# Norm chains cut into steps between other VectorE work, and feed-forward tokens normed one tile ahead

**Profile.** The page is one execution under the profiler, slowest core; times in us unless marked ns, Lnnn a source line. Parts: engine busy times, 40 slices in busy tenths (PEclk is TensorE's granted clock), DMA queues, the critical chain, the costliest instruction groups (busy, mean ns, idle before and its releaser), DMA issues. The chain is left out here.

```text
span 1163.1 us, 26777 instructions
## 1 busy us (share of the span) xinstructions
PE 964.5 (83%) x10797; PEld 633.9 (54%) x10798; DVE 651.2 (56%) x1589; ACT 385.5 (33%) x664; POOL 250.3 (22%) x228
## 2 busy tenths in 40 slices
PE   6388999999858688778989888999974799999992
PEld 4145666666622233445666565666664566666661
DVE  3547777677744547678687686876445322222220
ACT  1135555554303124334444343443211122222220
POOL 1110401010000002221212121210000255555552
PEclk9769999999959889889999898999955899999997
DMA  7210000000000000000000000000066033333334
GB/s 270 90 32 2 4 3 3 2 3 3 2 1 1 0 1 1 1 1 2 2 2 2 2 2 2 2 2 2 2 251 229 23 58 60 54 59 59 54 59 111
DMA packets 25730, 42.34 MB, mean 36 GB/s; under 512 B 6003, under 2 KB 19656, under 8 KB 25448
## 3 DMA queue, kind: packets, MB, share of 16 engines
q0 software_dynamic: 9408, 12.85, 6.9%
q1 hardware_dynamic: 13900, 25.45, 6.2%
q10 hardware_dynamic: 2316, 2.50, 0.6%
HBM read 28.22 MB, written 14.66 MB: 37 GB/s over the span
## 5 line engine op out<-in xcount | busy, mean ns | idle before, releaser
L602 DVE TENSOR_REDUCE nm<-s_ps 128x4 bf16<-128x220 f32 (+1 forms) x160 | 132.1, 842 | 87.2 <-PE s_ps L966 87.1
L823 ACT ACTIVATE prob<-st_ps 128x660 f32<-128x660 f32 (+1 forms) x128 | 110.1, 860 | 189.3 <-PE st_ps L997 189.3
L527 POOL TENSOR_TENSOR ru<-ru,rw 128x512 f32<-128x512 f32 x42 | 53.7, 1279 | 410.4 <-DVE rw L573 410.4
L1014 PE MATMUL ps_y<-prob,vblk 128*32 128x165 f32 (+2 forms) x1536 | 100.3, 290 | 3.4 <-DVE xT L610 2.6
L1014 PE MATMUL ps_y<-prob,ones_v 128*32 128x165 f32 (+2 forms) x1536 | 97.4, 284 | 0.0
L1486 POOL DMA_INDIRECT h_rows<-y_out,lane_add x49 | 77.4, 1580 | 89.4 <-DMA h_rows<-y_out,lane_add 79.1
L905 PE MATMUL ps_qk<-w_qk,xT 128*128 128x512 f32 x168 | 86.8, 641 | 2.2 <-DVE rw L573 1.8
L606 DVE RECIPROCAL rec<-ps_y 128x165 f32<-128x165 f32 x64 | 75.9, 1187 | 15.6 <-PE ps_y L1014 15.6
L1481 POOL DMA_INDIRECT x_in<-x_rows,lane_row x49 | 48.6, 991 | 137.5 <-POOLq L1285 118.6
L1014 PEld LDWEIGHTS ps_y<-prob,ones_v 128*32 128x32 f32 x1536 | 66.4, 111 | 10.9
L1014 PEld LDWEIGHTS ps_y<-prob,vblk 128*32 128x32 f32 x1536 | 56.5, 110 | 27.9 <-issue 8.1
(11 more groups left out here) (232 smaller groups left out, 1788.2 us busy)
## 6 DMA issues: line engine op xcount, KB each, us to landing
w<-in_w SPq DMA_DIRECT2D x16, 512.0 KB, 11.5
h<-in_txt SPq DMA_DIRECT2D x1, 2688.0 KB, 15.1
out<-h_rows SPq DMA_DIRECT2D x1, 2640.0 KB, 10.4
h_rows<-h SPq DMA_DIRECT2D x1, 2560.0 KB, 9.9
x_rows<-xhat_r SPq DMA_DIRECT2D x1, 2560.0 KB, 19.6
wide<-in_patches SPq DMA_DIRECT2D x3, 592.0 KB, 6.0
x_in<-x_rows,lane_row POOLq DMA_INDIRECT x49
h_rows<-y_out,lane_add POOLq DMA_INDIRECT x49, 3.8
```

Source lines behind the costliest of these rows:

```text
L527: nc.gpsimd.tensor_tensor(ru[t % NRU][:], ru[t % NRU][:], rw[t % 2][:], ALU.add).then_inc(roped, 1)
L602: nc.vector.tensor_reduce(y, x, AX.X, ALU.max, negate=True).then_inc(max_done, 1)
L823: nc.scalar.activation(prob[g % 2][:, :, 0:WE], st_ps[:, :, 0:WE], ACT.Exp, scale=HD ** -0.5).then_inc(exp_done, 1)
L1014: mm = nc.tensor.matmul(ps_y[r:r + 32, T * i + q0:T * i + q1], vblk[b % 2][:, c, u, :] if i == 0 else ones_v[:, :], prob[g % 2][:, j, o:o ...
```

**Old kernel.**

- time, median of 3 runs: 1162.24 us (1160.45 to 1163.12)
- the profiled execution's own time: 1164.94 us
- its span: 1163.1 us
- TensorE busy: 964.5 us (83%)
- VectorE busy: 651.2 us (56%)
- ScalarE busy: 385.5 us (33%)
- mean granted clock of TensorE: 0.913

**Computes.**

```python
h = tok(x, W, b, cls_token, pos_embedding)        # 16 x 37 tokens of 256
h = jnp.concatenate([h, txt], axis=1)             # 16 x 165 tokens
h = h + attn0(_layernorm(h), ...)                 # causal, 16 heads of 16, rotary
h = h + ffn0(_layernorm(h), U1, V1, b1, U2, V2, b2)
h = h + attn1(_layernorm(h), ...)
h = h + moe1(_layernorm(h), gate_w, w1, w2)       # 8 experts, top 2

def _layernorm(x, eps=1e-5):
    m, v = jnp.mean(x, -1, keepdims=True), jnp.var(x, -1, keepdims=True)
    return (x - m) / jnp.sqrt(v + eps)

def ffn0(x):                                      # 256 -> 64 -> 1024 -> 64 -> 256
    P = x @ U1
    H = gelu(P @ V1 + b1)
    return (H @ U2) @ V2 + b2

def attn1(x):
    kv = _ln(x, kvn_w, kvn_b) @ kv_w + kv_b       # a second norm on the normed x
    q  = _ln(x, qn_w, qn_b) @ q_w + q_b
    # rotary with a radius from x @ rh_w, a norm per head, softmax(q k^T / 4) v, out_w
```

**Patch.** row_norms is still used before the first attention. Its five later calls are replaced by norm_steps, which does the same arithmetic in numbered steps: each waits for the step before (norm_link) and then issues one to three instructions that don't depend on each other. A chain without the second norm has 15 steps (FIRST; nmr is no longer made there, since the feed-forward does not read it), one with it has 31 (SECOND). The steps are handed out, some at a time, between other VectorE work: tiles 0 to 17 in three slots of the first attention's last but one turn; tiles 18 to 20 in the eight places of step 0; tiles 0 to 2 at step 2, 3 to 6 at step 3, 7 to 13 at step 5, and 14 to 20, a group that LEVELS now has, in the eight slots of the second attention's turns 1 and 2. In the feed-forward, xhat(t + 1) is issued ahead of x_in(t), and xhat(0) ahead of the loop.

```diff
-        steps = Chain(nc.vector, sem("steps"))
+        steps, norm_link = Chain(nc.vector, sem("steps")), Chain(nc.vector, sem("norm_link"))
...
-        LEVELS = ((2, 7, NT), (3, 7, NT))
+        LEVELS = ((2, 7, NT), (3, 7, 14, NT))
+        FIRST, SECOND = 15, 31
...
+        def norm_steps(lo, hi, o, level=None):
+
+            x, m, q, r, v, z = bst[:, o, :], mean[:, o], var[:, o], rs[:, o], vtmp[:, o], vtmp2[:, o]
+            for n in range(lo, hi):
+                if n:
+                    norm_link.hold()
+                y, t, w = (r, z, v) if n < 15 else (v, ratio[:, o], z)
+                if n == 0:
+                    norm_link.count(nc.vector.tensor_tensor(m, x[:, :, 1], x[:, :, 4], ALU.add))
+                    norm_link.count(nc.vector.tensor_tensor(v, x[:, :, 1], x[:, :, 4], ALU.subtract))
+                    norm_link.count(nc.vector.tensor_tensor(q, x[:, :, 2], x[:, :, 5], ALU.add))
+                elif n == 1:
+                    norm_link.count(nc.vector.tensor_tensor(v, v, v, ALU.mult))
+                    norm_link.count(nc.vector.tensor_scalar(m, m, 0.5, None, ALU.mult))
+                    norm_link.count(nc.vector.tensor_scalar(q, q, 1.0 / D, None, ALU.mult))
+                elif n == 2:
+                    norm_link.count(nc.vector.scalar_tensor_tensor(out=q, in0=v, scalar=0.25, in1=q, op0=ALU.mult, op1=ALU.add))
+                elif n == 3:
+                    norm_link.count(nc.vector.tensor_scalar(v, q, EPS, None, ALU.add))
+                elif n in (4, 18):
+                    norm_link.count(nc.vector.tensor_scalar(y.bitcast(I32), w.bitcast(I32), 1, None, ALU.logical_shift_right))
+                elif n in (5, 19):
+                    norm_link.count(nc.vector.tensor_scalar(y.bitcast(I32), y.bitcast(I32), -1.0, float(0x5F3759DF), ALU.mult, ALU.add))
+                elif n in (6, 9, 12, 20, 23, 26):
+                    norm_link.count(nc.vector.scalar_tensor_tensor(out=t, in0=y, scalar=-0.5, in1=y, op0=ALU.mult, op1=ALU.mult))
+                elif n in (7, 10, 13, 21, 24, 27):
+                    norm_link.count(nc.vector.tensor_tensor(t, t, w, ALU.mult))
+                elif n in (8, 11, 14, 22, 25, 28):
+                    norm_link.count(nc.vector.scalar_tensor_tensor(out=y, in0=t, scalar=1.5, in1=y, op0=ALU.add, op1=ALU.mult))
+                elif n == 15:
+                    norm_link.count(nc.vector.tensor_tensor(z, r, r, ALU.mult))
+                elif n == 16:
+                    norm_link.count(nc.vector.tensor_tensor(z, z, q, ALU.mult))
+                elif n == 17:
+                    norm_link.count(nc.vector.tensor_scalar(z, z, EPS, None, ALU.add))
+                elif n == 29:
+                    norm_link.count(nc.vector.tensor_tensor(r, r, v, ALU.mult))
+                    norm_link.count(nc.vector.tensor_tensor(ratio[:, o], v, z, ALU.mult))
+                elif n == 30:
+                    nc.vector.scalar_tensor_tensor(out=nmr[:, o], in0=m, scalar=-1.0, in1=r, op0=ALU.mult, op1=ALU.mult).then_inc(level, 1)
...
+            def quiet(s, i, p):
+
+                k = 2 * i + p
+                if s == 0:
+                    if k == 0:
+                        dve.wait_ge(stat_done, NT)
+                    norm_steps(2 * k, min(2 * k + 2, FIRST), slice(18, NT))
+                elif s == 2 and k < 6:
+                    if k == 0:
+                        dve.wait_ge(stat_done_f, 3)
+                    norm_steps(6 * k, min(6 * k + 6, SECOND), slice(0, 3), normed[1])
+                elif s in (3, 5):
+                    o = slice(3, 7) if s == 3 else slice(7, 14)
+                    if k == 0:
+                        dve.wait_ge(stat_done_f, o.stop)
+                    norm_steps(4 * k, min(4 * k + 4, SECOND), o, normed[1])
+
+            xhat(0)
...
             for s in ffn_steps:
-                if s == 0:
-                    dve.wait_ge(stat_done, NT)
-                    row_norms(steps, cols=slice(18, NT))
                 if 0 <= s - 1 < FG:
                     dve.wait_ge(u_done, NF * s)
                     wait(dve, f_done, len([t for t in range(NT) if (128 * t + 127) // FN <= s - 2]))
@@ -1153,18 +1210,15 @@
                         wait(dve, h_done, NF * s)
                         nc.vector.tensor_copy(pT[(s + 1) % 2][:, :], ps_qk[:, 0:FN]).then_inc(p_ready, 1)
                     for t in ts[i:i + 1]:
-                        xhat(t)
+                        if t + 1 < NT:
+                            xhat(t + 1)
                         x_in(t)
+                    quiet(s, i, 0)
                     for t in done[i:i + 1]:
                         residual(t)
+                    quiet(s, i, 1)
                     if s in BESIDE:
                         beside(BESIDE[s], i)
-                if s in (1, 2):
-                    lo, hi = (0, 3) if s == 1 else (3, 7)
-                    dve.wait_ge(stat_done_f, hi)
-                    row_norms(steps, second=True, cols=slice(lo, hi), level=normed[1])
-            dve.wait_ge(stat_done_f, NT)
-            row_norms(steps, second=True, cols=slice(7, NT), level=normed[1])
 
         def feed_forward_scalar(act, beside):
 
@@ -1582,9 +1636,10 @@
                     slot = first.vector(dve)
                     for s in turns0:
                         for i in range(4):
-                            if i == 1 and s == B - 1:
-                                dve.wait_ge(first.stat_done, 18)
-                                row_norms(steps, cols=slice(0, 18))
+                            if i and s == B - 1:
+                                if i == 1:
+                                    dve.wait_ge(first.stat_done, 18)
+                                norm_steps(5 * i - 5, 5 * i, slice(0, 18))
                             if i == 3 and s == -2:
                                 embed_stats(dve, 7, 14)
                             if i == 3 and s == -1:
@@ -1600,6 +1655,11 @@
                     feed_forward_vector(dve, first.stat_done, slot)
                     for s in turns1:
                         for i in range(4):
+                            if s in (1, 2):
+                                k = 4 * (s - 1) + i
+                                if k == 0:
+                                    dve.wait_ge(stat_done_f, NT)
+                                norm_steps(4 * k, min(4 * k + 4, SECOND), slice(14, NT), normed[1])
                             slot(s, i)
 
                 @block.scalar
```

**Forecast.** The prediction took in-order TensorE's waiting during VectorE's norm chains as the bound: 22.4 us off the path, plus 5 for norming ahead, minus 3 for exposed steps, is 24.4 us, giving 1138 us, between 1128 and 1149.

**Effect.** The kernel now needs 2.8% less time.

| | before | after |
|---|---|---|
| time, median | 1162.0 us (1160.45 to 1163.12) | 1129.17 us (1127.3 to 1130.15) |
| ratio, with its 95% interval | | 0.9716 (0.97 to 0.9733) |
| span of the profiled execution | 1163.1 us | 1127.4 us |
| mean granted clock of TensorE | 0.913 | 0.921 |

The account below looks back on a forecast made before the run.

Parts of the forecast that it names:

- The bound, in-order waiting behind norm chains: Around the feed-forward no engine is full; in-order TensorE stands still during VectorE's norm chains, its next tile queued behind them.
- The gaps of the three feed-forward chains: Chains of tiles 18 to 20, 0 to 2 and 3 to 6: 4.0 us, 4.5 of 4.89 us, and about as much removed.
- Norming one tile ahead: Feed-forward: removes the 0.39 us wait for xh_f from some 20 tiles, up to 8 us, of which 5 counted.
- The clock, left to the range: TensorE's granted clock may shift with fewer gaps; given no size of its own, allowed for in the range.
- The chain in the first attention: Chain of tiles 0 to 17, 4.26 us long, where TensorE has other work queued; 1.5 us counted as gain.
- The last chain: Its 7.91 us gap goes; tiles 7 to 20 move among second attention's slots, some 12 us of steps, 3 exposed.
- the forecast's strongest way to end slower: Steps in crowded slots delay row maxima and reciprocals by up to 1.8 us in 16 places; about 1166 us.

**Why the prediction was right in its direction and short in its size.**

The main cause of the gain: TensorE works in order and stood still in the feed-forward until VectorE had normed its next tile, 26.6 us in 13 places between 339 and 438 us of the span, the longest behind norm chains of 4 to 7 us; that waiting is gone, and with it much of the half clock that followed it. Forecast were 24.4 us in all, for a time of 1138 us in a range of 1128 to 1149; 32.8 us came, and 1129.17 us lies at the low edge of the range. The mechanism was right, its largest terms were partly mis-sized, and the errors went both ways, so that the sum is closer than its parts.

- **The bound, in-order waiting behind norm chains: right.** Most of the time came out of those waits. TensorE runs the same 10,797 products, for 964.5 us before and 961.5 us after.
- **The gaps of the three feed-forward chains, counted as 4.0, 4.5 and 4.5 us: the third was mis-sized.** In the trace they were 4.83, 4.89 and 7.35 us. The third was set equal to the second since it stands at the same place of the next step; but that step finishes four tiles instead of three, the fourth late, so that TensorE had work for only 0.7 us when the chain began (its products ended at 402.30 us, the chain began at 401.59 us), where one step earlier it had 3.1 us.
- **Norming one tile ahead, counted as 5 us beside the chains: the step that failed.** It was put as a term of its own, 0.39 us for each of some 20 tiles. On top of the cut chains it brought 11.4 us (32.8 us with both, 21.4 us with the chains cut and no look-ahead, where the forecast had 19.4 for the chains). With it alone the kernel took 1142.56 us, where the kernel before took 1166.09 us beside it, 23.5 us less. Half of that comes from three tiles: with only the tiles behind the three chains normed ahead of them it took 1152.01 us against 1165.59 us, 13.6 us less, as TensorE then runs on beside an uncut chain (the gap of 4.89 us was down to one wait of 1.17 us, that of 7.35 us to one of 4.31 us). The other half, 13.1 us with all tiles ahead but those three, was mis-sized because 0.39 us was the shortest of these waits: there were 15 beside the three gaps, twelve of them 0.81 to 1.82 us, 14.4 us in all. As the forecast had said, TensorE now waits for the copy out of ps_t instead in some places, 2.7 us in 4 of them.
- **Two terms that were added do not add.** Cutting the chains alone gave 21.4 us and the look-ahead alone 23.5 us, together 44.9 us, but the kernel with both gained 32.8 us. A gap that is closed once cannot be closed again.
- **The clock, left to the range: a term of its own.** With the chains and their waits kept, and matrix products of no use put in TensorE's gaps behind feed-forward steps 1 and 2, the kernel became 7.3 us faster (ratio 0.9943, 0.9924 to 0.9962). Behind the first gap the same 15 products took 3.93 us at a granted clock of 1.00, and 6.12 us at 0.62 without the filling. In the kernel after, of the 24.2 us gained around the feed-forward's steps 1 and 2 (64.1 to 39.9 us), 6.2 us is shorter busy time of TensorE at a higher clock. Some of it is lost again: TensorE's busy time over the whole execution fell by only 3.0 us.
- **The chain in the first attention, counted as 1.5 us: right for the waiting, without the clock behind it.** Cut into three parts between the reciprocals it brought the next output projection 1.48 us earlier. Another 2.09 us came behind it, where the same ten products took 3.98 us at a granted clock of 1.00 in place of 6.07 us at 0.50.
- **The last chain, counted as 7.9 us gained and 3 us given back: wrong in its balance.** Its gap of 7.91 us went, but its steps cost 4.4 us in feed-forward step 5 and 3.0 us in the second attention's turns 1 and 2. With that chain put back as one block behind the feed-forward and the rest of the change kept, the kernel took 1127.77 us, no more than with the steps. The steps' places were the forecast's strongest way to end slower, with up to 1.8 us in each of 16; they cost 7.4 us in all, under 0.5 us each.

So the sum was short by some 8 us, from errors on both sides: the feed-forward up to early in its step 3 gave 30.2 us, clock included (four stretches of 13.36 + 14.55 + 22.41 + 27.13 us fell to 8.40 + 12.19 + 13.80 + 13.87 us, and the one ahead of them by 1.0 us), where the three chains were counted as 13 and the look-ahead as 5; the chain in the first attention gave 3.6 us, where 1.5 were counted, and the last chain 0.4 us, where 4.9 were counted. How the part that the overlapping fixes share is to be split between them has no single answer, and that the clock's part is caused by the gaps is shown by a run for two of them only.

**What to carry to other kernels.**

Before cutting a serial chain on one engine, look at what the in-order neighbour needs right behind it: here three instructions issued ahead of their chains gave 13.6 us, every tile normed one ahead 23.5 us, and cutting all the chains 21.4 us. Small steps were free where the engine was waiting anyway; spread over slots in which it was the busy one, they cost what the block cost. Don't add the gains of two fixes that close the same gap, size a wait by all its occurrences rather than by one row, and look at the granted clock behind each gap: behind two gaps of 12.2 us together it cost another 5.9 us.

**What the hardware showed that was not expected.**

- A gap of 4.89 us on TensorE left the clock at half for part of the next step: four products took 1.87 us instead of 1.02. Products of no use in the gap removed that.
- A VectorE instruction on 3 columns took 0.16 us and one on 18 columns 0.18 us, and each link of a chain 0.20 to 0.21 us; so a chain costs nearly the same whatever its tiles, and splitting tiles 7 to 20 into two groups adds a whole chain of 31 steps. The Trainium skill, page "VectorE: DVE Perf Modes", section "The TRN2 errata — SBUF-src ops pay a fixed extra latency per instruction", says that instructions of VectorE whose source is in SBUF pay a fixed cost each, beside what grows with their size; this trace agrees, with the 0.16 and 0.18 us.
- Beside GpSimd such an instruction took over seven times as long. The timeline of the kernel after, steps of the chain of tiles 7 to 13, VectorE and GpSimd:

```profile
416.09 0.60 DVE L279 TENSOR_TENSOR vtmp<-vtmp 128x7 f32<-128x7 f32 x1
416.62 0.16 DVE L280 TENSOR_SCALAR mean<-mean 128x7 f32<-128x7 f32 x1
416.69 1.23 DVE L281 TENSOR_SCALAR var<-var 128x7 f32<-128x7 f32 x1
```

```profile
415.95 0.72 POOL L580 TENSOR_TENSOR ru<-ru,ln_wb 128x256 f32<-128x256 f32 x1
416.63 1.26 POOL L569 TENSOR_TENSOR ru<-ru,rw 128x512 f32<-128x512 f32 x1
```

The 1.23 us of the small instruction end at 417.92 us, with GpSimd's addition (417.89 us). In feed-forward steps 2 and 3, with GpSimd idle at that moment, the same line took 0.16 us on 3 and 4 columns. The Trainium skill, page "SBUF — State Buffer", section "SBUF: two separate sides", has a pair of ports that GpSimd shares with such VectorE instructions as use both read ports for one tensor or read two tensors from SBUF: whichever starts first holds it for its whole instruction. These rows agree with it. No run here took GpSimd away, so it is argued, not shown.
